# Low parts two rows back in a lead-in, and rows' roots between two weight splits on GpSimd

### What does this kernel compute?

```python
x = _layernorm(x + _L0_attn_ref(x, L0_attn_mask, L0_attn_weight, L0_attn_bias), axis=-1)
x = _layernorm(x + _L0_xattn_ref(x, ctx_1024, ctx_1024, 0, mask_SxS2_ff0), axis=-1)
x = _layernorm(x + _L0_ffn_ref(x, ...), axis=-1)       # hidden + gate * (aux @ Wvd.T @ Wvu.T)
x = _layernorm(x + _L1_attn_ref(x, L1_attn_weight_qkv, L1_attn_weight_proj), axis=-1)
x = _layernorm(x + _L1_xattn_ref(x, ctx_1024, ctx_1024, 0, mask_SxS2_ff0), axis=-1)
x = _layernorm(x + _L1_ffn_ref(x, L1_ffn_A_w, L1_ffn_B_w, L1_ffn_Wq_w, L1_ffn_keys), axis=-1)
```

### What does the change do?

It reorders instructions on three engines and adds or removes none. On DVE the low parts of row c-2, not of row c-1, follow the moments of row c; the last two rows' low parts come after the loop. On PE three rows' gate terms, not two, are formed ahead of the first turned row, and each of the four turned rows of the loop is followed by the gate term three rows ahead. On POOL the seven roots of the first half, which came after the splits of the first two weight units, now come as rows 0 and 1 ahead of the first split, rows 2 and 3 ahead of the second, and rows 4, 5 and 6 ahead of the third.

```diff
@@ GpSimd @@
             for i, (G, u, j) in enumerate(splits):
-                if i == 2:
-                    for c in range(NC):
+                if i < 3:
+                    for c in ((0, 1), (2, 3), (4, 5, 6))[i]:
                         root(EARLY0 + c)
@@ TensorE @@
             pe.wait_ge(ld_wvu, 32)
-            take_aux(0, 0)
-            take_aux(0, 1)
+            for c in range(NC - FIRST):
+                take_aux(0, c)
             for c in range(FIRST):
                 turn_row(0, c, acc[:, c, :])
-                if c + 2 < NC:
-                    take_aux(0, c + 2)
-            take_aux(0, NC - 1)
+                take_aux(0, NC - FIRST + c)
@@ VectorE @@
             for c in range(NC):
                 gated_sum(0, c, acc[:, c, :])
                 moments(EARLY0 + c, acc[:, c, :])
-                if 0 < c <= FIRST:
-                    low_part(0, c - 1)
-            for c in range(FIRST, NC):
+                if c >= 2:
+                    low_part(0, c - 2)
+            for c in range(NC - 2, NC):
                 low_part(0, c)
```

### What did one profiled run look like?

The page is one execution under the profiler, slowest core; times in us unless marked ns, Lnnn a source line. Parts: engine busy times, 40 slices in busy tenths (PEclk is TensorE's granted clock), DMA queues, the critical chain, the costliest instruction groups (busy, mean ns, idle before and its releaser), DMA issues. The chain is left out here.

```text
span 3254.9 us, 67042 instructions
## 1 busy us (share of the span) xinstructions
PE 3086.3 (95%) x25912; PEld 2573.2 (79%) x25912; DVE 1804.2 (55%) x4632; ACT 1340.0 (41%) x3692; POOL 872.4 (27%) x751
## 2 busy tenths in 40 slices
PE   5999999986899999999999999999999699999997
PEld 3888888874788888888878888888887588888886
DVE  6788888885434432444253323333243488888885
ACT  2777877783211111111111111111111487877773
POOL 2222222212423432243225332443233001111110
PEclk8999999996899999999999999999999799999998
DMA  9777787763112311231144111221124555556651
GB/s 279 191 188 190 191 202 189 183 149 99 53 58 79 91 53 58 72 91 59 51 164 143 53 59 61 83 79 52 52 72 162 157 146 152 153 151 153 152 147 36
DMA packets 226622, 386.73 MB, mean 119 GB/s; under 512 B 55953, under 2 KB 177137, under 8 KB 225794
## 3 DMA queue, kind: packets, MB, share of 16 engines
q1 hardware_dynamic: 222848, 380.25, 42.2%
q10 hardware_dynamic: 3458, 2.20, 0.2%
HBM read 291.46 MB, written 90.91 MB: 117 GB/s over the span
## 5 line engine op out<-in xcount | busy, mean ns | idle before, releaser
L749 ACT ACTIVATE L_probs<-L_masked,L_least 112x375 f32<-112x375 f32 x1024 | 627.9, 615 | 79.1 <-DVE L_least L878 74.9
L878 DVE CUSTOM_DVE_ANT_0 L_masked<-L_scores,L_nmask 112x375 f32<-112x375 f32 x1024 | 553.1, 544 | 172.3 <-PE L_scores L482 135.3
L1445 PE MATMUL sa_banks<-both_hi,sa_w_hi 128*128 128x480 f32 (+2 forms) x1536 | 559.7, 364 | 2.0 <-DVE both_lo L1706 2.0
L1445 PE MATMUL sa_banks<-both_lo,sa_w_hi 128*128 128x480 f32 (+2 forms) x1536 | 550.2, 358 | 0.0
L1445 PE MATMUL sa_banks<-both_hi,sa_w_lo 128*128 128x480 f32 (+2 forms) x1536 | 549.5, 358 | 0.0
L487 PEld LDWEIGHTS L_turned<-ident_sb,L_probs 112*125 112x125 f32 x3072 | 456.2, 189 | 106.0 <-issue 48.1
L487 PE MATMUL L_turned<-ident_sb,L_probs 112*125 112x112 f32 x3072 | 525.2, 280 | 6.5 <-ACT L_probsT L744 3.3
L482 PE MATMUL L_scores<-L_krep,L_qrep 128*112 128x376 f32 x1024 | 417.2, 408 | 8.1 <-DMA L_qrep<-query_parts 6.2
L744 ACT COPY L_probsT<-L_turned 125x336 f32<-125x336 f32 x768 | 337.4, 439 | 175.2 <-PE L_turned L487 168.1
L1747 DVE TENSOR_TENSOR sa_acc<-sa_acc,sa_banks 128x512 f32<-128x512 f32 x224 | 154.1, 688 | 416.5 <-PE sa_banks L1504 416.5
L1504 PE MATMUL sa_banks<-sa_p_hi,sa_o_hi 128*128 128x512 f32 x896 | 365.2, 408 | 0.0
(11 more groups left out here) (289 smaller groups left out, 5054.2 us busy)
## 6 DMA issues: line engine op xcount, KB each, us to landing
L_qrep<-query_parts SPq DMA_DIRECT2D x256, 224.0 KB, 6.2
sa_raw<-in_wqkvU_dram SPq DMA_DIRECT2D x96, 512.0 KB, 3.5
L_krep<-ctx_parts SPq DMA_DIRECT2D x256, 188.0 KB, 4.3
sa_raw<-in_wprojU_dram SPq DMA_DIRECT2D x64, 512.0 KB, 3.5
query_parts<-L_qT_hi SPq DMA_DIRECT2D x64, 224.0 KB, 8.3
query_parts<-L_qT_lo SPq DMA_DIRECT2D x64, 224.0 KB, 9.4
L_xcur<-x SPq DMA_DIRECT2D x32, 448.0 KB, 5.0
L_val<-in_ctx_dram SPq DMA_DIRECT2D x64, 187.5 KB
```

Of the source, the lines that this page charges most:

```text
L749: nc.scalar.activation(probs[0:S, e % 4, :], masked[0:S, e % 4, :], ACT.Exp, bias=least[0:S, e:e + 1], scale=-1.0, accum_out=rsum[0:S, e:e ...
L878: v.tensor_tensor_reduce(out=masked[0:S, n % 4, :], in0=scores[0:S, (NH * t + n) % 3, 0:T], in1=nmask[0:S, :], scale=1.0, scalar=HUGE, op0 ...
L1445: mm = pe.matmul(feat[u % 2][i][:, 0:t.stop - t.start], a[:, u % 2, k, :], b[:, k, t], start=(n == 0), stop=(n == 3 * KT - 1))
```

### How fast was the old version?

| | us |
|---|---|
| median of 3 runs | 3253.34 (3253.17 to 3255.41) |
| the profiled execution, its own time | 3256.68 |
| its span in the profile | 3254.9 |
| PE busy | 3086.3 (95%) |
| DVE busy | 1804.2 (55%) |
| ACT busy | 1340.0 (41%) |
| POOL busy | 872.4 (27%) |

### What was predicted before the run?

With DVE's round trip gone, PE's own work bounds the lead-in: four 5.61 us pairs from 803.8 end at 826.2, with 0.2 for waits the first product is 8.3 us earlier. 3253.3 - 8.3 = 3245.0 us, range 3239.5 to 3249.5.

### Faster or slower?

The kernel needs nearly the same time, 0.27% less.

The changed kernel takes 3244.94 us (median of 7 runs, 3241.4 to 3250.42) against 3255.41 us before (median of 7, 3253.17 to 3257.75). The ratio is 0.9973, 95% interval 0.9963 to 0.9982: 8.8 us less, between 5.9 and 12.0.

A forecast was written before the change was run, and what follows sets the result against it.

The forecast's parts named there:

- PE's own queue: Middle stage's lead-in: what bounds it after the change, four pairs of turned row and gate term at 5.61 us each.
- the 0.2 us it allowed for waits: Lead-in, first turned row to first weight product: 0.2 us allowed for waits beyond PE's four pairs.
- 8.3 was forecast: End of the lead-in: the first weight product starts about 8.3 us earlier than 834.7 us.
- the third gate term: Moves ahead of the first turned row, where PE waited for the normalized row anyway; no added cost claimed.
- some 6 us of slack that row 2's root has: Roots queued behind a 2.35 us split subtraction: row 2's has some 6 us of slack against PE's queue.
- 3.8 as before: Start of the weight products: the first 3.8 us ran at clock 0.50 before; what follows the lead-in only shifts.
- the 3245.0 forecast: Whole kernel: 3253.3 us less 8.3 us, expected between 3239.5 and 3249.5 us.

### Why was the prediction right?

**The main cause.** The kernel gains because DVE no longer waits for high parts that ScalarE makes only after normalizing the next row. Before, a row of the lead-in took 7.7 to 8.1 us in a round trip: DVE's moments of a row, GpSimd's root, ScalarE's norm of that row, only then the high parts of the row before, then DVE's low parts, and only then DVE's next sum. One such round in the trace before, from the moments to the low parts:

```profile
819.40 0.21 DVE L1693 BATCH_NORM_AGGREGATE sa_mv<-sa_st 128x2 f32<-128x12 f32 x1
...
820.78 0.26 POOL L1352 TENSOR_SCALAR sa_nbias<-sa_mv,sa_rstd 128x1 f32<-128x1 f32 x1 [0.17 <-issue]
821.08 1.24 ACT L1566 ACTIVATE sa_acc<-sa_acc,sa_nbias,sa_rstd 128x1024 f32<-128x1024 f32 x1 [5.35 <-POOL sa_nbias L1352]
...
822.29 0.56 ACT L1581 CAST both_hi<-sa_banks 128x480 fp32r<-128x480 f32 x1
...
822.88 0.19 DVE L1705 TENSOR_TENSOR both_lo<-sa_banks,both_hi 128x32 fp32r<-128x32 f32 x1 [3.28 <-ACT both_hi L1581]
```

DVE stood idle for 3.3 us of each, four times, 13.2 us in all. With the low parts two rows back that wait is 0.7 us in all, and the time from the first turned row to the first weight product fell from 30.92 to 22.43 us. DVE's new order alone brings it to 26.37 us and the kernel to 0.9986 of before (95% interval 0.9976 to 0.9995).

**What bounds the rest.** The prediction said that PE's own queue is left, four pairs of a turned row and a gate term at 5.61 us each: 22.44 us. Measured: 22.43 us, with PE busy 22.40 of 22.40 us, so the 0.2 us it allowed for waits were not needed, and the lead-in gained 8.49 us where 8.3 was forecast.

**PE's part.** The prediction took the third gate term to be free ahead of the first turned row. It was: from the first gate term to the first turned row it is 9.12 us before and 9.02 after. But this order pays only together with DVE's: alone it gained 0.69 us (30.92 to 30.23), and on top of DVE's new order 3.94 us (26.37 to 22.43). As long as the round trip sets the pace, moving work on PE only moves its idle time. The 3.94 us look like one gate term (3.78 us), but they are not. With DVE's order alone PE was busy for 23.30 us, only 0.87 more than 22.43, because its last two gate terms ran side by side, eight matmuls in 4.58 us. For the other 3.07 us it waited for the low parts of row 3, which DVE makes after row 5's sum. PE's new order forms row 5's gate term one turned row earlier, and that wait goes.

**GpSimd's part.** The prediction called it harmless, for some 6 us of slack that row 2's root has. With the seven roots put back after the splits this stretch took 22.43 us all the same, and that part alone left it at 30.93. It is worth nothing in this stretch, in either direction. With the roots put back the slack is 5.4 us; with the whole change row 2's root starts 2.1 us later and 3.3 us remain (its norm ends at 815.73, PE turns the row at 818.99). Ahead of the first turned row a small gain is left open: from the first gate term to it, it is 9.0 to 9.1 us in four of the traces, and 9.29 and 9.43 with DVE's or PE's new order alone, where the first root came right behind the second split.

**What was off.** The weight products began with 5.4 us at a granted clock of 0.50, not 3.8 as before, so that 0.7 us were given back: from the first product to the fifth turned row 8.49 us instead of 7.77. To the fifth turned row the gain is then 7.77 us (38.69 to 30.92). This is not firm: with GpSimd's roots put back the products ran at 0.50 for 3.7 us and the gain to the same point was 8.61.

**The total.** The forecast of 8.3 us lies within the measured 5.9 to 12.0. That 3244.94 us came out so near the 3245.0 forecast is luck in part: it was counted from a median of 3253.34, and over all seven runs the kernel before had 3255.41. The 2.7 us by which the difference of medians (10.5) exceeds the 7.8 of the lead-in were not traced to the change. The whole middle stage, from its first load to its last output product, fell from 1765.0 to 1757.8 us, 7.2. With GpSimd's roots put back it fell by 9.1 us, with DVE's order alone by 3.1, with PE's order alone by 0.2 and with GpSimd's alone by nothing. The stages around it, whose instructions are the same, differ by up to 4.8 us (ahead) and 3.6 us (behind) between the traces: what follows the middle stage took 706.5 us in the trace before and 702.9 to 703.3 in all the others, also in those whose lead-in was as long as before, so that this difference does not come from the lead-in.

### What carries over to other kernels?

When several engines hand rows to each other and each works in order, look at the timeline for the engine that is half idle with the same wait in every row: the cure is to let it take up a result one row later, so that the result is there when it comes, and it costs only the order of the instructions. Moving work of another engine into gaps pays only after that: here 0.7 us alone and 3.9 us afterwards, most of it because the engine that had waited now gets its input sooner. A reordering on an engine with slack can be left out; read the slack first, as the time between when its result is there and when it is asked for.

### What did the runs show of the hardware?

TensorE was busy without a gap for 22.4 us with transposes and 64-row gate terms in turn, and its granted clock stayed at 0.50, 1.2 GHz, all that time; it rose only 5.4 us into the 128-row weight products, and after 3.3 to 4.6 us of them in the other kernels. With DVE's part alone, where two gate terms ran side by side behind the last turned row, it rose toward their end (0.50 up to 825.4 us, 0.61 over the next 0.4 us, 1.00 from 825.8 us on), stayed up while PE stood idle, and was back at 0.51 over the first 3.3 us of the products. In the kernel before, two gate terms side by side at the start of the lead-in, 4.98 us, left it at 0.50.

Two gate terms with no transposes between them overlap on TensorE. One alone, four matmuls, takes 3.78 us; two together took 4.58 us with DVE's part alone and 4.98 at the start of the lead-in before, and later in the kernel before six matmuls took the 3.78 us of four at the same clock, 0.50:

```profile
824.27 3.78 PE L1417 MATMUL sa_banks<-sa_wvu,sa_zT 64*128 64x512 f32 x6
```

The kernel keeps the operands of even and odd rows in different halves of the 128 partitions (`r = BOT * (c % 2)` in `take_aux`); that this is what lets them overlap is argued from the kernel, and no run shows it by itself. In the changed order a turned row stands between any two of the last four gate terms, so each runs alone; whether pairs of them would shorten the lead-in further was not tried.

DVE's last operation on the gate, 128x14 with both inputs in SBUF, took 2.16 us when GpSimd's 2.34 us subtraction had started 0.2 us ahead of it, both ending at 796.0 us, and 0.17 us when GpSimd was idle. Timeline before, then after:

```profile
793.64 2.34 POOL L1388 TENSOR_TENSOR sa_w_lo<-sa_raw,sa_w_hi 128x1024 fp32r<-128x1024 f32 x1
793.85 2.16 DVE L1780 SCALAR_TENSOR_TENSOR sa_gate<-sa_t,sa_u 128x14 f32<-128x14 f32 x1
```

```profile
797.73 0.17 DVE L1778 SCALAR_TENSOR_TENSOR sa_gate<-sa_t,sa_u 128x14 f32<-128x14 f32 x1
```

The Trainium skill, page "SBUF — State Buffer", section "SBUF: two separate sides", says that a DVE operation with two SBUF inputs and a GpSimd operation that reads SBUF exclude each other, the later one waiting out the whole of the earlier; the trace agrees, with 2.16 us against 0.17. The 2 us were worth nothing here, because the first sum waited for PE's gate term in either case.
